# Three ternary copies before the additions of their rounds, and the third transposed in another PSUM bank

### What is the reference?

```python
# attention, per head: two softmaxes over halves of q and k
a1 = softmax(q1 @ k1.T * scale); a2 = softmax(q2 @ k2.T * scale)
out = (a1 - lam * a2) @ v                # then RMS norm per head, and @ wo
# feed-forward: w_fc (2048 x 512) and w_proj (512 x 2048) become ternary
scale = clip(mean(abs(w), axis=1), 1e-5, None)
tern  = clip(round(w / scale), -1, 1)    # -1, 0 or 1
h = x @ (tern_fc * scale).T + gate * (x @ v.T @ fast_b.T @ u.T)
r = maximum(h, 0)
y = (r * r) @ (tern_proj * scale).T
```

### Which lines change?

In the seven pairs from P = 57 on, the block m = 2 is transposed into bank 7 in place of bank 6. It waits until both sums of the pair before have been read from bank 7; the block m = 3 waits for the copy of m = 1 and no longer for that of m = 2; and the sum in round 5, which writes bank 7, waits for the copy of m = 2. On VectorE each copy is issued ahead of the second slot's addition of its round, and so behind the first slot's. The last part, made behind the last pair, stays in bank 6.

```diff
+def ternary_bank(i, m):
+    return 7 if m == 2 and i < NP - 1 else 6
...
@@ pe_sum, j == 0
                 if 3 * X + 24 < 24 * B:
                     tile_read(e, 3 * X + 25)
+                elif X > NPAIR - NP:
+                    e.wait_ge(s_tt, 4 * (X - (NPAIR - NP)) - 1)
...
@@ pe_ternary
-            u4 = 4 * i + m
+            u4, bk = 4 * i + m, ternary_bank(i, m)
             e.wait_ge(s_tern, u4 + 1)
-            if u4:
-                e.wait_ge(s_tt, u4)
+            if bk == 7:
+                e.wait_ge(s_rln, 2 * (NPAIR - NP + i) + 2)
+            elif u4:
+                e.wait_ge(s_tt, u4 - 1 if m == 3 and i < 7 else u4)
             else:
                 tile_read(e, 24 * B - 1)
             for k in range(4):
-                t = e.transpose(ps[:, 6, k * 128:(k + 1) * 128], tt[:, (4 * m + k) * 128:(4 * m + k + 1) * 128], ident[:])
+                t = e.transpose(ps[:, bk, k * 128:(k + 1) * 128], tt[:, (4 * m + k) * 128:(4 * m + k + 1) * 128], ident[:])
...
@@ dve_turn_ternary
-            e.tensor_copy(dst, ps[:, 6, :].rearrange("p (k n) -> p k n", k=4)).then_inc(s_tt, 1)
+            e.tensor_copy(dst, ps[:, ternary_bank(i, m), :].rearrange("p (k n) -> p k n", k=4)).then_inc(s_tt, 1)
...
@@ vector_program
-                        dve_add(e, P, 2 * d + half)
                         if tile >= 1 and d in TERNARY and half == 1:
                             dve_turn_ternary(e, tile - 1, TERNARY.index(d))
+                        dve_add(e, P, 2 * d + half)
```

### What does the profiler show before the change?

How to read it: one execution, slowest core, us unless ns; L and a number is a source line. 1 busy time by engine, 2 the same in 40 slices (tenths; PEclk the granted TensorE clock), 3 DMA queues, 4 the chain that set the end, 5 groups by cost and what they waited for, 6 DMA issues and landing times.

```text
span 3920.9 us, 57542 instructions
## 1 busy us (share of the span) xinstructions
PE 3780.6 (96%) x21960; PEld 2070.3 (53%) x21960; DVE 3191.6 (81%) x3082; ACT 2824.7 (72%) x3681; POOL 2.0 (0%) x14
## 2 busy tenths in 40 slices
PE   6799999999999999999999999888899999999999
PEld 5344444444444444444444444332378888888887
DVE  5699999999999999999999999889855555555554
ACT  2598889899888988988988988888633333333333
POOL 0000000000000000000000000000000000000000
PEclk9899999999999999999999999999999999999999
DMA  5545445444445444454454444343101010101010
GB/s 194 128 106 115 99 111 111 113 100 112 112 100 112 108 107 111 108 120 100 106 115 106 100 105 111 91 93 81 38 13 38 27 38 22 43 22 43 22 43 22
DMA packets 226419, 338.23 MB, mean 86 GB/s; under 512 B 87280, under 2 KB 107760, under 8 KB 225584
## 3 DMA queue, kind: packets, MB, share of 16 engines
q1 hardware_dynamic: 226096, 333.88, 35.2%
HBM read 180.72 MB, written 150.99 MB: 85 GB/s over the span
## 4 chain that ended last, share of the span: by engine, by line
PE 77%; ACT 9%; DVE 8%; issue 4%; SPq 1%; DMA 1%; DVEq 0%; ACTq 0%
PE ps L608 17%; PE ps L583 13%; PE ps L708 12%; PE ps L688 12%; PE ps L521 8%; DVE acc L1296 6%; ACT pr L965 5%; PE ps L664 5%; PE ps L630 3%; PE ps L524 3%; PE ps L693 1%; ACT rl L971 1%; ACT rl L975 1%; ACT xin L919 1%; PE ps L738 1%
## 5 line engine op out<-in xcount | busy, mean ns | idle before, releaser
L965 ACT ACTIVATE pr<-ps 128x1024 f32<-128x1024 f32 x2048 | 1982.0, 1030 | 265.5 <-PE ps L583 259.5
L1296 DVE TENSOR_TENSOR acc<-acc,pr 128x2048 f32<-128x2048 f32 x752 | 1719.9, 2287 | 50.3 <-ACT pr L965 18.6
L608 PE MATMUL ps<-pr,vst 128*32 128x512 f32 x8192 | 1023.9, 602 | 0.0
L583 PE MATMUL ps<-qst,kst 50*128 50x512 f32 x4096 | 809.5, 462 | 65.5 <-ACT pr L965 44.6
L583 PEld LDWEIGHTS ps<-qst,kst 50*128 50x128 f32 x4096 | 342.7, 184 | 750.5 <-ACT pr L965 539.3
L1109 ACT ACTIVATE rb<-ps,scf 128x512 f32<-128x512 f32 x256 | 176.3, 689 | 389.5 <-PE ps L693 389.5
L608 PEld LDWEIGHTS ps<-pr,vst 128*32 128x32 f32 x8192 | 207.3, 109 | 429.6 <-issue 416.4
L708 PE MATMUL ps<-tP,hh_ 128*128 128x512 f32 x1024 | 404.4, 395 | 1.9 <-DVE hl_ L1532 1.9
L688 PE MATMUL ps<-yh,tT 128*128 128x512 f32 x1024 | 404.8, 395 | 0.0
L688 PE MATMUL ps<-yl,tT 128*128 128x512 f32 x1024 | 399.8, 390 | 0.0
L708 PE MATMUL ps<-tP,hl_ 128*128 128x512 f32 x1024 | 399.2, 390 | 0.0
(11 more groups left out here) (168 smaller groups left out, 3445.8 us busy)
## 6 DMA issues: line engine op xcount, KB each, us to landing
qst<-q_scratch SPq DMA_DIRECT2D x128, 384.0 KB, 6.2
kst<-k_scratch SPq DMA_DIRECT2D x128, 384.0 KB, 9.5
q_scratch<-stg SPq DMA_DIRECT2D x168, 256.0 KB
k_scratch<-stg SPq DMA_DIRECT2D x168, 256.0 KB
v_scratch<-vsg SPq DMA_DIRECT2D x64, 256.0 KB, 3.0
vst<-v_scratch SPq DMA_DIRECT2D x128, 128.0 KB, 5.4
xr<-in_L_attn_x_dram SPq DMA_DIRECT2D x64, 256.0 KB
x_scratch<-xr SPq DMA_DIRECT2D x64, 256.0 KB
```

Of the source, the lines that this page charges most:

```text
L583: ins = e.matmul(ps[:, 2 * c + hh, :], kst[rows, r, j, t * 128:(t + 1) * 128], qst[rows, r, j, c * 512:(c + 1) * 512], start=True, stop=True)
L608: ins = e.matmul(ps[32 * c4:32 * c4 + 32, 4 + j, :], vst[:, r, t, 32 * hh:32 * hh + 32], pr[:, sl, c, hh, :], start=(t == 0), stop=(t == 7 ...
L965: e.activation(pr[:, sl, c, :, :], ps[:, 2 * c:2 * c + 2, :], ACT.Exp, scale=SCALE).then_inc(s_exp, 1)
L1296: e.tensor_tensor(acc[:, j, :], old, new, ALU.add).then_inc(s_add, 1)
```

### How fast was the old version?

| | us |
|---|---|
| median of 3 runs | 3920.47 (3919.33 to 3921.55) |
| the profiled execution | 3922.69 |
| its span in the trace | 3920.9 |
| TensorE busy | 3780.6 (96%) |
| VectorE busy | 3191.6 (81%) |
| ScalarE busy | 2824.7 (72%) |

### What happened to the run time?

The kernel needs nearly the same time, 0.45% less.

The kernel takes 3903.29 us (median of 5 runs, 3901.85 to 3905.95) against 3921.01 us before (5 runs, 3919.33 to 3922.93): 17.7 us less, a ratio of 0.9955 (95% interval 0.9941 to 0.9969).

The account below looks back on a forecast made before the run. No engine being full, TensorE's round 3 wait for VectorE's copy in seven pairs was taken as the bound: 3920.47 - 12.5 = 3908.0 us, taken as 3908.3 us with a little given back; range 3905.0 to 3913.5 us.

Parts of the forecast that it names:

- the wait was on the path and either half removes it: Round 3, last batch: scores come late behind TensorE's wait, ScalarE idles 2.10 us; bank 7 or earlier copy each remove it.
- VectorE does not become the next limit: VectorE's additions behind the moved first and fourth copies: 0.58 us of idle time still left at the second place.
- the prediction's strongest rival: Three moved copies on VectorE delay additions and exponentials in seven pairs: 14.3 us without gain, 3934.8 us; chance of slower 0.03.
- the term of 12.5 us: TensorE's wait before the third transposes in round 3, seven pairs: 12.5 us in all, nearly all expected back.
- a little being given back: Over the whole kernel, slightly less than the 12.5 us is won: 3908.3 us taken in place of 3908.0.

### Why the direction was right and the gain too small

**The main cause.** In the last batch TensorE stood in round 3 of seven pairs until VectorE had copied the second ternary block out of bank 6. The change takes this wait away, and that is 16.48 us of the timed gain of 17.7 us. The kernel took 3921.01 us before and 3903.29 us with the change, and with everything of the change kept and only such a wait put back it took 3921.51 us, against 3921.41 us for the kernel before in the same series (ratio 0.9992 to 1.0010). The part of a pair in which the wait lay (from the sum of round 1 to that of round 5) went from 157.25 to 140.77 us over the seven pairs, and to 155.78 us with the wait put back.

**Right: the wait was on the path and either half removes it.** The prediction read this from ScalarE's 2.10 us of idle time behind the wait of 1.70 us. With the other bank alone the kernel took 3904.22 us, with the copies first alone 3906.02 us; there one wait of 0.62 us was left, ahead of a fourth block.

**Right in the outcome, not in its margin: VectorE does not become the next limit.** The prediction expected that 2.96 - 1.70 - 0.68 = 0.58 us of idle time would be left ahead of the addition behind the fourth copy. The 2.96 us came from one of the three pairs with a lowered clock; the four others had 1.93 to 2.08 us there, which by the same sum leaves less than nothing (-0.45 to -0.30 us). After the change this addition starts without idle time behind the copy in all seven pairs. It costs nothing all the same: with the copies behind the addition the pairs are as long (20.11 to 20.13 us against 20.10 to 20.12). That the copies would hold up additions and exponentials, 14.3 us in the prediction's strongest rival, did not show.

**Wrong: the size of the wait.** The step that failed is the term of 12.5 us. The prediction took the idle time recorded ahead of the third transposes as all there was to win, put what follows the wait at nothing, and forecast 3908.3 us, "a little being given back". Nothing was given back, and the wait cost 16.48 us, in three terms:

- The recorded waits: 12.5 us (6.8 in four pairs, 5.7 in three).
- The restart of the matmuls, about 0.2 us in each pair (the four pairs without a lower clock gained 1.90 to 1.91 us for a wait of 1.70), 1.4 us. A row's busy time runs to the modelled end of its last matmul, but a group can start before the modelled end of the one before it: 0.49 us from start to start after the change (2608.39 to 2608.88 us), where the first has 0.66 us of busy time. Before, the two starts lay 2.36 us apart (2613.78 to 2616.14 us). By this the wait cost the difference, 1.87 us, not the recorded 1.70 us.
- The lower clock: in three of the seven pairs the wait was followed by about 3 us at 1.2 GHz (granted clock of the part 0.93, eight products in 1.79 to 1.94 us in place of 1.07). These three gained 0.82 to 0.87 us more than wait and restart explain, 2.55 us. In the kernel before with the wait filled with transposes that nobody reads, the clock was 1.00 in all seven, these three parts lost 0.81 to 0.88 us more than the four others, and the kernel took 3917.09 us against 3921.41 us.

12.5 + 1.4 + 2.55 = 16.45 us, against 16.48 us in the traces. The last two terms are read off the same traces, so the sum closing does not test them; the start-to-start times and the filled wait do. The profile before had the third term in it: the windows from 2600 to 2650, 2700 to 2750 and 2750 to 2800 us had a granted clock of 0.97, where those from 2100 to 2450 us had 1.00. The prediction used no clock.

**What is not the change's.** The timed gain is 17.7 us, 1.2 us more than the 16.48 us. The traces show 1.29 us in one more place, the part from the last pair's sum of round 5 to its second sum: 32.49 us before (mean clock 0.89) and 31.20 us after (0.95). This part is 33.18 us (0.85) with the bank alone and 33.22 us (0.85) with the order alone, though the wait is gone in both; it is 32.62 us (0.90) with the wait put back and 31.20 us (0.95) with the filled wait, whose pairs are not like those of the whole change. One trace of each can't say more than that it goes with the clock; it isn't counted as a gain of the change, and why the clock differs there stays open.

### What carries over to other kernels?

A wait of TensorE can be worth more than the idle time in its row (16.5 us for 12.5 us here): measure from start to start of the groups on either side, and look at the granted clock of the windows behind it. Before an idle time is taken from one pair as a margin, look whether that pair is a usual one. When a transpose into a reused bank waits for a copy that stands behind long additions in another engine's order, either remedy can do: here a second bank alone brought 16.4 us in the seven pairs, and moving the copy ahead of one addition 15.3 us. A wait that can't be removed can be filled with matmuls that nobody reads, if their place is free: that gave 3.0 us in the seven pairs here (4.3 us timed, 95% interval 0.8 to 7.8).

### What did the runs show of the hardware?

A wait of 1.7 us, between busy groups of matmuls, was followed by some 3 us at TensorE's lower level in some cases and not in others. Before, three of seven pairs show it, the one with a wait of 2.3 us and two of the six with 1.7 us; with the wait put back three of seven again, the one with 2.1 us and two of the six with 1.5 us, partly others. With the wait gone (by the whole change, by the bank alone, or by the order alone, which left one of 0.62 us) or filled, no pair shows it. At the lower level the eight products took 1.79 to 1.94 us for 1.07, yet a stretch grew by only 0.82 to 0.87 us: TensorE's busy time in it grew by 1.2 us (18.50 to 19.7 us), and part of that took the place of idle time.

The Trainium skill, page "TensorE: Matmul & The Clock Gate", section "A second HAM failure mode: psum-queue depth-cycling", reports of another kernel, in bf16, that frequent short idle times of TensorE between groups of matmuls made its clock swing between the two levels. The traces here agree with it in kind: with one wait in each pair, the clock was 0.93 in three pairs and 1.00 in four with the same matmuls.
